# Latent attention: values computed by query, scores packed in banks, exponentials over three and two banks in turn, one bank for projections

### Which function is being tuned?

```python
# L0_attn_a on layernorm(x): x is [8, 4096, 1024], one sequence of 4096 tokens per core
B, S, _ = x.shape                     # 16 heads, D_H = 64, D_HR = 32, latent 256
c_q  = x @ W_DQ
Q    = concat([(c_q @ W_UQ) per head [64], rope((c_q @ W_QR) per head [32])])
c_kv = x @ W_DKV
K    = concat([(c_kv @ W_UK) per head [64], rope(x @ W_KR) [32], the same for all heads])
V    = (c_kv @ W_UV) per head [64]
scores  = clip(einsum('bhqd,bhkd->bhqk', Q, K), -80, 80)
scores  = where(causal, scores, -inf)
weights = softmax(scores / sqrt(96), axis=-1)
attn    = einsum('bhqk,bhkd->bhqd', weights, V)
x = x + attn @ W_O
x = x + ffn(layernorm(x))             # 1024 -> 256 -> 4096, gelu, -> 256 -> 1024
x = x + attn_b(layernorm(x))          # 16 heads, causal window of 256, biases
x = x + ffn(layernorm(x))
```

### What was edited?

Scores are now laid in blocks of one bank (one key tile, one head, 512 queries); on the diagonal, pieces of several tiles are packed so that every bank is full. Units hold three and two of these banks in turn (banks 0 to 2 and 3 to 4), with one exponential for each. The values are computed by query: 128 queries of pt are the stationary operand, and 65 columns of V and ones move; banks 5 and 6 collect the sums with queries on partitions and the denominators as columns. At the end of a chunk VectorE takes the reciprocals and multiplies straight from PSUM, half a chunk at a time; the Ln and Exp of ScalarE, the copy and the multiplication of GpSimd are gone. The projections have bank 7 alone, and both halves of one are put into the same unit. aD is stored by token, and is read back for the output projection by transposing DMA. There are eight pt tiles in place of six.

```diff
+SIDE_AT0 = 10
...
-    units = sum(4 * c + 4 for c in range(NC)) - 8
+    span = sum(8 * c + 5 for c in range(NC))
     sides = {}
     for i, unit in enumerate(todo):
         for half in range(2):
-            sides.setdefault(4 + (2 * i + half) * units // (2 * len(todo)), []).append(unit + (half,))
+            at = SIDE_AT0 + i * (span - SIDE_AT0 - 12) // len(todo) + half * 0
+            sides.setdefault(at, []).append(unit + (half,))
     return sides
...
-def a2_units(NC):
-    return [(p, c, u, 4 * c + 4) for p in range(NP) for c in range(NC) for u in range(4 * c + 4)]
-
-
-
+def a2_blocks(NC):
+
+    blocks = []
+    for p in range(NP):
+        for c in range(NC):
+            blocks += [(p, c, u, h) for u in range(4 * c + 2) for h in range(2)] + [(p, c, 4 * c + 2, 0)]
+    return blocks
+
+
+def score_parts(c, u, h):
+
+    if u <= 4 * c:
+        return [(0, 512, h, u, 0)]
+    if u == 4 * c + 1:
+        return [(128, 512, h, u, 128), (0, 128, h, u + 2, 384)]
+    return [(0, 256, 0, u, 256), (256, 512, 1, u, 256)]
+
+
+def value_parts(c, u, h):
+
+    if u <= 4 * c:
+        return [(t, t * 128, h, u) for t in range(4)]
+    if u == 4 * c + 1:
+        return [(1, 128, h, u), (2, 256, h, u), (3, 384, h, u), (3, 0, h, u + 2)]
+    return [(2, 0, 0, u), (3, 128, 0, u), (2, 256, 1, u), (3, 384, 1, u)]
...
-    aD = dscr("aD", [NP, 128, S])
+    aD = dscr("aD", [S, D])
...
-        pt = [put("pt%d" % i, 1024, BF16) for i in range(6)]
-        accs = [put("accs%d" % i, 1024, F32) for i in range(2)]
...
-        A2U = a2_units(NC)
+        A2B = a2_blocks(NC)
         NPC = NP * NC
-        G = len(A2U)
-        GP = G // NP
+        GPB = len(A2B) // NP
         LAG = 3
 
-        ENDS = {g: i for i, g in enumerate(g for g, x in enumerate(A2U) if x[2] == x[3] - 1)}
+        UB = [0]
+        while UB[-1] < len(A2B):
+            UB.append(min(len(A2B), UB[-1] + (2 if len(UB) % 2 == 0 else 3)))
+        G = len(UB) - 1
+        UNIT = [g for g in range(G) for i in range(UB[g], UB[g + 1])]
+        END = [i for i, x in enumerate(A2B) if x[2] == 4 * x[1] + 2]
+        PV = [[] for g in range(G + LAG + 1)]
+        for i in range(len(A2B)):
+            late = any(UB[UNIT[i]] <= z < i for z in END)
+            PV[UNIT[i] + LAG + late].append(i)
+        SIDE_IN = [[] for g in range(G)]
+        for p in range(NP):
+            for at, todo in SIDES[p].items():
+                SIDE_IN[UNIT[p * GPB + at]] += [(p,) + x for x in todo]
+
+        def slot(g):
+            return g % 2 * 3
...
-                if k:
-                    for t in range(4):
-                        e.dma_start_transpose(
-                            out=att[a][:].rearrange("p (r j) -> p r j", r=8)[:, :, t * 128:t * 128 + 128],
-                            in_=aD2[c * 512 + t * 128:c * 512 + t * 128 + 128, :]).then_inc(sem["att_ld%d" % a], 16)
-                else:
-                    e.dma_start(out=att[a][:].rearrange("p (r j) -> p r j", r=8),
-                                in_=src[:, :, c * 512:c * 512 + 512].rearrange("r p j -> p r j")
-                                ).then_inc(sem["att_ld%d" % a], 16)
+                for t in range(4):
+                    e.dma_start_transpose(
+                        out=att[a][:].rearrange("p (r j) -> p r j", r=8)[:, :, t * 128:t * 128 + 128],
+                        in_=src[c * 512 + t * 128:c * 512 + t * 128 + 128, :]).then_inc(sem["att_ld%d" % a], 16)
...
-            for g in range(G + LAG):
+            for g in range(G + LAG + 1):
                 if g < G:
-                    p, c, u, nk = A2U[g]
-                    s = p % 2
-                    if u == 0 and p == 0:
-                        e.wait_ge(sem["k0_sb"], c + 1)
-                        e.wait_ge(sem["q0_sb"], 2 * (c + 1))
-                        e.wait_ge(sem["kr_cp0"], 48 * NC)
-                    elif u == 0:
-                        e.wait_ge(sem["k_sb"], (p - 1) * NC + c + 1)
-                        e.wait_ge(sem["q_sb"], 2 * ((p - 1) * NC + c + 1))
-                        if p == 1 and c == 0:
-                            e.wait_ge(sem["kr_cp1"], 64)
                     if g >= 2:
                         e.wait_ge(sem["ex_sb"], g - 1)
-                    o = max(0, u - 4 * c) * 128
-                    for h in range(2):
-                        ins = e.matmul(bank((g % 2) * 2 + h, o, 512), KB[s][h][:, u * 128:u * 128 + 128],
-                                       QB[s][h][:, c * 512 + o:c * 512 + 512], start=True, stop=True)
+                    for z in range(UB[g], UB[g + 1]):
+                        p, c, u, h = A2B[z]
+                        s = p % 2
+                        if u == 0 and h == 0 and p == 0:
+                            e.wait_ge(sem["k0_sb"], c + 1)
+                            e.wait_ge(sem["q0_sb"], 2 * (c + 1))
+                            e.wait_ge(sem["kr_cp0"], 48 * NC)
+                        elif u == 0 and h == 0:
+                            e.wait_ge(sem["k_sb"], (p - 1) * NC + c + 1)
+                            e.wait_ge(sem["q_sb"], 2 * ((p - 1) * NC + c + 1))
+                            if p == 1 and c == 0:
+                                e.wait_ge(sem["kr_cp1"], 64)
+                        parts = score_parts(c, u, h)
+                        for lo, hi, hh, key, q0 in parts:
+                            ins = e.matmul(bank(slot(g) + z - UB[g], lo, hi), KB[s][hh][:, key * 128:key * 128 + 128],
+                                           QB[s][hh][:, c * 512 + q0:c * 512 + q0 + hi - lo],
+                                           start=((lo, hi, hh, key, q0) == parts[0]),
+                                           stop=((lo, hi, hh, key, q0) == parts[-1]))
                     ins.then_inc(sem["sc_ps"], 1)
-                    for kind, cc, i, half in SIDES[p].get(g % GP, []):
-                        b = 6 + side % 2
-                        side += half
-                        if half == 0:
-                            take(b)
-                        if kind == "K":
-                            ins = keys(b, p + 1, cc, (half,))
-                            if half:
-                                ins.then_inc(sem["k_ps"], 1)
-                                drained[b] = ("k_sb", p * NC + cc + 1)
-                        elif kind == "Q":
-                            ins = queries(b, 2 * (p + 1) + i, cc, (half,))
-                            if half:
-                                ins.then_inc(sem["q_ps"], 1)
-                                drained[b] = ("q_sb", 2 * (p * NC + cc) + i + 1)
-                        else:
-                            ins = vals(b, (p + 1) // 2, cc, i, (half,))
-                            if half:
-                                ins.then_inc(sem["v_ps"], 1)
-                                drained[b] = ("v_sb", 2 * (p // 2 * NC + cc) + i + 1)
-                if g >= LAG:
-                    p, c, u, nk = A2U[g - LAG]
+                for z in PV[g]:
+                    p, c, u, h = A2B[z]
                     n = p * NC + c
-                    e.wait_ge(sem["pt_rdy"], g - LAG + 1)
-                    if u == 0:
+                    v = UNIT[z]
+                    e.wait_ge(sem["pt_rdy"], v + 1)
+                    if u == 0 and h == 0:
                         if p < 2:
                             e.wait_ge(sem["v0_sb"], 2 * (c + 1))
                         else:
                             e.wait_ge(sem["v_sb"], 2 * ((p // 2 - 1) * NC + c + 1))
-                        if n:
-                            e.wait_ge(sem["acc_sb"], n)
-                    o = max(0, u - 4 * c) * 128
-                    vo = u * 384 + (p % 2) * 192
-                    for h in range(2):
-                        ins = e.matmul(bank(4 + h, o, 512), VB[p // 2 % 2][:, vo + h * 64:vo + h * 64 + 128],
-                                       pt[(g - LAG) % 6][:, h * 512 + o:h * 512 + 512],
-                                       start=(u == 0), stop=(u == nk - 1))
+                    for t, col, hh, key in value_parts(c, u, h):
+                        if u == 0 and h == 0 and n and t % 2 == 0:
+                            e.wait_ge(sem["acc_sb"], 2 * n - 1 + t // 2)
+                        o = t % 2 * 132 + hh * 65
+                        vo = key * 384 + (p % 2) * 192 + hh * 127
+                        col += (z - UB[v]) * 512
+                        ins = e.matmul(bank(5 + t // 2, o, o + 65), pt[v % 8][:, col:col + 128],
+                                       VB[p // 2 % 2][:, vo:vo + 65],
+                                       start=(u == 0 and h == 0 and t % 2 == 0),
+                                       stop=((u == 4 * c + 1 and h == 1 and t == 1)
+                                             or (u == 4 * c + 2 and hh == 1 and t == 3)))
                     ins.then_inc(sem["pv_ps"], 1)
+                for p, kind, cc, i, half in SIDE_IN[g] if g < G else []:
+                    if half == 0:
+                        take(7)
```

(167 more changed lines are left out.)

### What did one profiled run look like?

How to read it: one execution, slowest core, us unless ns; L and a number is a source line. 1 busy time by engine, 2 the same in 40 slices (tenths; PEclk the granted TensorE clock), 3 DMA queues, 4 the chain that set the end, 5 groups by cost and what they waited for, 6 DMA issues and landing times.

```text
span 2712.6 us, 49110 instructions; the slowest of 8 cores (2700.2 to 2712.6 us)
## 1 busy us (share of the span) xinstructions
PE 2469.0 (91%) x13040; PEld 1092.9 (40%) x13040; DVE 1680.5 (62%) x4049; ACT 1976.7 (73%) x2708; POOL 638.5 (24%) x671
## 2 busy tenths in 40 slices
PE   5879889898988889888879999999999997899999
PEld 2433343333433334333324444444444443344443
DVE  5756676667666676666554757646777778345343
ACT  3579999999999999999954444547877885444545
POOL 3311111101011110112123423411111113444341
PEclk9999999999999999999999999999999998899999
DMA  9310000000000000005416554556788799734642
GB/s 229 106 25 7 9 7 7 9 7 10 5 9 9 7 9 5 11 7 95 122 32 122 154 163 143 155 142 102 143 143 142 145 157 170 148 101 117 156 113 90
DMA packets 400820, 225.94 MB, mean 83 GB/s; under 512 B 336560, under 2 KB 370224, under 8 KB 400432
## 3 DMA queue, kind: packets, MB, share of 16 engines
q1 hardware_dynamic: 394224, 200.78, 31.5%
q0 software_dynamic: 6336, 22.02, 4.9%
HBM read 99.80 MB, written 58.72 MB: 58 GB/s over the span
## 4 chain that ended last, share of the span: by engine, by line
PE 71%; ACT 12%; DVE 5%; issue 5%; DMA 3%; SPq 1%; POOL 1%; ACTq 0%; DVEq 0%; POOLq 0%
PE psum L745 13%; PE psum L782 12%; ACT pt L997 10%; PE psum L888 8%; PE psum L801 7%; PE psum L832 7%; PE psum L822 7%; PE psum L883 4%; PE psum L909 2%; PE psum L811 2%; PE psum L695 2%; PE psum L844 2%; DVE accs L1223 2%; PE psum L934 1%; DMA xa<-x 1%
## 5 line engine op out<-in xcount | busy, mean ns | idle before, releaser
L997 ACT ACTIVATE pt<-psum 128x1024 bf16<-128x1024 f32 (+3 forms) x1152 | 1042.5, 951 | 74.2 <-PE psum L745 62.3
L745 PE MATMUL psum<-QB,KB 128*128 128x512 bf16 (+3 forms) x2304 | 648.1, 363 | 89.4 <-ACT pt L997 78.4
L782 PE MATMUL psum<-pt,VB 128*128 128x512 bf16 (+3 forms) x2304 | 646.1, 362 | 63.8 <-DVE accs L1223 46.0
L1208 DVE TENSOR_SCALAR pt<-pt 128x1024 bf16<-128x1024 bf16 x896 | 421.9, 483 | 356.9 <-ACT pt L997 354.8
L1026 ACT ACTIVATE hid<-psum,b_s 128x512 bf16<-128x512 f32 x512 | 352.5, 689 | 357.1 <-PE psum L822 351.8
L1410 POOL TENSOR_TENSOR atn<-accs,lnd 64x512 bf16<-64x512 f32 x128 | 165.6, 1293 | 1072.6 <-ACT lnd L1010 1049.2
L745 PEld LDWEIGHTS psum<-QB,KB 128*128 128x128 bf16 x2304 | 182.9, 97 | 424.8 <-issue 348.0
L1097 ACT ACTIVATE pq<-psum,nmx 128x384 bf16<-128x384 f32 (+2 forms) x512 | 270.6, 571 | 110.1 <-DVE nmx L1317 105.7
L1317 DVE CUSTOM_DVE_ANT_0 psum<-psum,swab_s 128x384 f32<-128x384 f32 (+2 forms) x512 | 270.3, 570 | 128.7 <-PE psum L909 81.6
L782 PEld LDWEIGHTS psum<-pt,VB 128*128 128x128 bf16 x2304 | 216.3, 97 | 312.4 <-issue 113.6
L822 PE MATMUL psum<-pl,W_v 128*128 128x512 bf16 x1024 | 305.1, 380 | 2.2 <-DVE pl L1266 2.2
(11 more groups left out here) (107 smaller groups left out, 2758.6 us busy)
## 6 DMA issues: line engine op xcount, KB each, us to landing
xa<-x SPq DMA_DIRECT2D x32, 512.0 KB, 9.2
xr<-x SPq DMA_DIRECT2D x32, 512.0 KB, 9.5
x2D<-xr SPq DMA_DIRECT2D x32, 512.0 KB, 2.8
out<-xr SPq DMA_DIRECT2D x32, 512.0 KB, 2.6
xr<-x2D SPq DMA_DIRECT2D x28, 512.0 KB, 6.2
aD<-atn SPq DMA_DIRECT2D x64, 128.0 KB, 2.2
att<-aD SPq DMA_DIRECT2D x8, 1024.0 KB, 8.3
xnD<-xb SPq DMA_DIRECT2D x32, 256.0 KB, 2.1
```

The costliest lines, as they stand in the source:

```text
L745: ins = e.matmul(bank((g % 2) * 2 + h, o, 512), KB[s][h][:, u * 128:u * 128 + 128], QB[s][h][:, c * 512 + o:c * 512 + 512], start=True, st ...
L782: ins = e.matmul(bank(4 + h, o, 512), VB[p // 2 % 2][:, vo + h * 64:vo + h * 64 + 128], pt[(g - LAG) % 6][:, h * 512 + o:h * 512 + 512], s ...
L997: e.activation(out=pt[g % 6][:].rearrange("p (h j) -> p h j", h=2)[:, :, o:512], in_=psum[:, (g % 2) * 1024:(g % 2) * 1024 + 1024] .rearra ...
L1208: e.tensor_scalar(out=pg, in0=pg, scalar1=P_HI, scalar2=P_LO, op0=ALU.min, op1=ALU.max).then_inc(sem["pt_rdy"], 1)
```

### How long did it take before?

| what | value |
|---|---|
| time, median of 3 runs | 2719.61 us (2718.11 to 2750.81) |
| the profiled execution | 2714.11 us, span of its slowest core 2712.6 us |
| busy over the span | PE 91%, ACT 73%, DVE 62%, POOL 24% |
| first and last score matmul of latent attention | 153.2 us, 1390.3 us |
| 500 to 1000 us: busy of 500 us | PE 441.8, ACT 466.6, DVE 336.0, POOL 67.4; granted clock 1.00 |
| the same stretch, the two Ln of a chunk's end | 25 each, mean 630 ns each |
| the same stretch, the copy accs<-psum on DVE | 25, mean 1224 ns |

### What happened to the run time?

Change in run time: -3.7%.

The changed kernel takes 2620.43 us (median of its four runs; the profiled execution 2609.67 us, span of its slowest core 2608.1 us). The ratio to the kernel before is 0.9625, 95% interval 0.9569 to 0.968: 3.75% of 2719.61 us, about 102 us less. The forecast of 2583 us was 37 us too low; the range of 2540 to 2650 us held the time.

The account below looks back on a forecast made before the run. ScalarE was taken to bound latent attention: about 1005 us of work plus allowances of 50, 30 and 15 us gave about 1100 us, 137 us less. 2720 - 137 gave 2583 us, range 2540 to 2650.

Parts of the forecast that it names:

- ScalarE's work: Latent attention: ScalarE's load falls from 1160 to about 1005 us, 118 us from chunk ends and 40 us from fewer exponentials.
- That the time follows ScalarE's work: Latent attention: ScalarE stays the limit with little slack, 2.38 us for a pair of units against TensorE's 2.03 us.
- Allowances: Latent attention, added to ScalarE's load: 50 us for projections, 30 us for chunk ends, 15 us for start and drain.
- TensorE's cost: Latent attention: 8448 value matmuls at 45 ns each take 380 us in place of 460; TensorE needs some 930 us.
- The strongest counter-case: Value matmuls with weight loads come at 97 ns, 820 us; TensorE needs 1370 us, kernel about 2870 us; chance of slower 0.04.
- Two costs that the forecast called free: Copies and GpSimd's product in latent attention were off the path; the later stage's transposing loads should hide behind TensorE.

### Why was the prediction right in direction and range, and 37 us too low?

**The main cause.** The change frees two engines that were both near their limit, and each counts. Kernels with a part of the change show it, by the length of the latent attention stage. It took 1237.1 us before, and 1119.5 us with the full change. With only the Ln, Ln and Exp of the chunk ends taken from ScalarE it took 1185.3 us (52 us less). With, in addition, the values computed by query, scores packed, the copy dropped, eight tiles of weights and one bank for the projections, all in units of two banks, it took 1106.4 us (79 us less); the units of three and two banks in the full change cost 13 us of this. The other order gives other shares: with the full change but the three instructions put back the stage took 1195.8 us, so there the rest brings 41 us and their removal 76. How much belongs to which part thus depends on what was done before it; together they bring 117.6 us. The forecast worked out some 80 us less work for TensorE, and gave it no part of the gain, since it held ScalarE alone for the limit.

Of the 79 us, 21 are work of ScalarE's exponentials (1046.9 to 1026.1 us), and 55 are its waits (141.9 to 87.0 us). Of the 141.9 us, in the kernel that only left out Ln and Exp, 128.3 were for TensorE's scores. TensorE's value matmuls went from 646.4 to 447.4 us busy, both with their latency; by their spacing, an estimate, from 460 to 8448 x 0.046 = 389 us. That most of the 79 us is TensorE's is read from these rows. Which of the parts changed together in that step gives how much was not tried apart.

**ScalarE's work, right.** The forecast read 1005 us of exponentials after the change; they took 1000.9. A pair (three and two banks) takes 2.38 us. The Trainium skill, page ScalarE: Activation LUTs, section What ACT_TABLE_LOAD costs, gives 186 ns + 0.833 ns a column for an activation with immediate scale and bias and an overlap of about 93 ns between two back to back. The traces agree within 4%, with 1451, 1018 and 591 ns at 1536, 1024 and 512 columns, where the formula, as an estimate, gives 1466, 1039 and 613, and with 2.38 us for 1.451 + 1.018.

**That the time follows ScalarE's work, wrong.** This is the step that failed. The forecast compared sums: ScalarE 2.38 us a pair of units, TensorE 2.03 (its own terms, 5 x 0.218 + 20 x 0.045, give 1.99), so ScalarE sets the pace. The chain of waits of the changed kernel (start us, length us, what) shows a loop that neither sum holds:

```profile
607.03 1.46 ACT pt L1033
608.49 0.14 issue
608.62 0.81 PE psum L779 x3
609.43 0.14 PE psum L800 x4
609.58 1.46 ACT pt L1033
611.04 0.14 issue
611.18 0.81 PE psum L779 x4
611.99 0.14 PE psum L800 x4
612.14 1.46 ACT pt L1033
```

An exponential over three banks takes 1.46 us; 0.14 us later TensorE starts the three score matmuls into the same three banks, because there is only one such slot; they take 0.81 us, another 0.14 us pass (filed under the next value matmuls), and the next three-bank exponential starts: 2.55 us for five banks (607.03, 609.58, 612.14). The two-bank exponential fits beside it and hardly waits (20.7 us over 423 of them, where those over three banks wait 108.4). On ScalarE it looks like this (start, length, idle before in brackets):

```profile
801.09 2.38 ACT L1033 ACTIVATE pt<-psum 128x1536 bf16<-128x1536 f32 x2 [0.19 <-PE psum L800]
803.64 2.36 ACT L1033 ACTIVATE pt<-psum 128x1536 bf16<-128x1536 f32 x2 [0.18 <-PE psum L800]
```

The gap of 0.18 us, 422 times, is 76 us, an estimate; the forecast had no term for it. When the two-bank exponentials were taken over one bank only (591 ns in place of 1018), 178 us less work for ScalarE, the stage stayed at 1121 us and the period at 2.55 us. When all units were given two banks, the loop (1.02 + 0.14 + 0.59 + 0.14 = 1.89 us) was no longer than two exponentials, seven of which then took 6.76 us without a gap, and the stage became 13 us shorter in spite of 211 more of them.

**Allowances, too large, which hid the miss.** The forecast set aside 50 us for projections, 30 us for chunk ends and 15 us for start and drain. Projections cost about 20 us, an estimate: without 176 of the 216 the stage was 16 us shorter. TensorE stands idle inside the loop (0.67 us at a time before the three-bank scores), and two projection matmuls of 0.43 us mostly fit there. With the measured terms put in, 1001 us of exponentials, 76 of the loop's gap, 20 of projections and 12 of the store below are 1109 us of the stage's 1119; the 10 us that are left for chunk ends, start and drain were not measured by themselves. The forecast had 1005 + 95 = 1100. So two missing terms, 76 and 12 us, were mostly made up for by allowances about 65 us too large (95 in place of 30), and that the stage came within 20 us is in part luck. Of the 37 us by which the forecast was too low, 20 arose in this stage and 11 in the later ones; the 6 that are left lie in the spread between cores and between runs.

**TensorE's cost, right.** The strongest counter-case, value matmuls at 97 ns each as long as a weight load, didn't come: they follow each other every 46 ns, while a load lasts 98 ns, so the loads overlap. (That case's sum was a little off too: 1370 us in place of 1237 gives 2853 us, not 2870.) The Trainium skill, page TensorE: Matmul & The Clock Gate, section LDWEIGHTS (loading the stationary operand), puts a load of P columns at P / 1.2 ns, which makes 107 ns for 128 as an estimate; here one lasts 98 ns, which is what counts for this kernel, and that is its length, not its spacing.

**Two costs that the forecast called free.** It said that the copy and GpSimd's product were off the path. For GpSimd's product the profile before agrees: all engines together waited 0.6 us for it. The copy was not quite off it: TensorE's value matmuls waited 46.0 us for it at the chunk ends, and wait 36.1 us for VectorE's divisions now (10.5 of it for the store told next); what this is worth in time was not tried. Copy and product together also kept the stores off the path: VectorE now divides straight into the tile that is stored, with two such tiles, and during the last pair, when the feed-forward's weights are loaded, one store took 29.00 us to land. VectorE waited 11.9 us for it and TensorE 10.5 us for VectorE (the other cores show 7.1 to 12.1 and 5.7 to 10.7 us). Before, it was GpSimd that waited 18.5 us for such a store, and no other engine shows a wait of that length there. With four such tiles in place of two the stage was 11.7 us shorter. And the transposing loads of the output projection were to hide behind TensorE: from the first to the last matmul of that projection 349.2 us passed before and 356.8 us after (medians of the cores). The queue of the sync engine in the changed kernel, and one load in the kernel before:

```profile
1453.66 5.80 SPq L527 DMA_TRANSPOSE att<-aD  x4
1459.62 1.89 SPq L541 DMA_DIRECT2D xr<-x  x4
```

```profile
1512.23 0.39 SPq L494 DMA_DIRECT2D att<-aD  x1
```

Four transposing loads hold the queue for 5.80 us where one plain load held it for 0.39, and the loads of xr stand behind them; between 1450 and 1620 us the chain of waits goes through these four transposing loads at four chunks in a row, then at three of them through the loads of xr (8.34, 7.58 and 7.67 us) and at one through a load of att (4.59 us); before, it goes through a load of xr at one chunk (12.47 us). That this is the cause of the 7.6 us is read from the chain and was not tried.

### What carries over to other kernels?

Where a producer and a consumer share buffers, price the loop of each buffer (consumer, wake, producer, wake) beside the sum of work of each engine: here the larger of them was the period. The sums gave 2.38 us for five banks, the loop of the three-bank slot 2.55 us, and 2.55 was measured. Slots of unequal size made the larger one the pace-maker: five banks in slots of three and two were slower by 13 us than four banks in slots of two and two. When two engines are both near the limit, taking work from one pays only until the other is reached (here 116 us taken, 52 us gained), and more comes once the second is relieved too (117.6 us in all). Before an intermediate copy is dropped, ask what it decoupled: here a slow store behind it then stopped VectorE for 11.9 us and TensorE for 10.5 us.

### What was not expected of the hardware?

A store of 128 KB in rows of 256 bytes in the changed kernel, with a median of 2.0 us to landing, took 29.00 us beside the loads of the feed-forward's weights. In the output projection between 1450 and 1610 us one transposing load held the sync engine's queue for 1.3 to 2.3 us; the plain load of the whole tile in the kernel before held it for 0.38 to 0.51 us. Beside the loads of the feed-forward's weights four transposing loads held it for 20.02 us, and two plain ones there for 0.38 and 3.09 us.
